# Stores of a tile on two DMA queues: SyncE's and ScalarE's by turns

**Profiler page.** How to read it: one execution, slowest core, us unless ns; L and a number is a source line. 1 busy time by engine, 2 the same in 40 slices (tenths; PEclk the granted TensorE clock), 3 DMA queues, 4 the chain that set the end, 5 groups by cost and what they waited for, 6 DMA issues and landing times.

```text
span 688.0 us, 7951 instructions
## 1 busy us (share of the span) xinstructions
PE 551.6 (80%) x2784; PEld 258.7 (38%) x2784; DVE 583.5 (85%) x624; ACT 35.8 (5%) x65; POOL 0.7 (0%) x6
## 2 busy tenths in 40 slices
PE   5688788787888878788787888878888787887874
PEld 3243343443434333343343434334343333433332
DVE  3688889888898888989888898888989888898886
ACT  2000010000001000010000100000010000100000
POOL 0000000000000000000000000000000000000000
PEclk9989999999999999999999999999999999999999
DMA  8999999999999999999999999999999999999898
GB/s 362 412 430 426 426 428 423 425 424 425 409 434 415 411 425 400 432 412 410 430 401 426 396 431 418 409 427 395 433 413 412 429 397 428 409 421 418 361 429 373
DMA packets 28952, 285.33 MB, mean 415 GB/s; under 512 B 3216, under 2 KB 3216, under 8 KB 6160
## 3 DMA queue, kind: packets, MB, share of 16 engines
q1 hardware_dynamic: 26784, 269.50, 93.7%
q10 hardware_dynamic: 2160, 15.73, 5.4%
HBM read 25.17 MB, written 260.05 MB: 415 GB/s over the span
## 4 chain that ended last, share of the span: by engine, by line
PE 42%; DVE 27%; issue 25%; DMA 5%; DVEq 1%; SPq 0%
PE products L227 37%; DVE staging L269 23%; PE products L189 5%; DVE staging L272 4%; DMA out<-staging 4%; DMA x_sb<-x 1%; DVEq L253 1%; DVEq L94 0%; SPq L146 0%
## 5 line engine op out<-in xcount | busy, mean ns | idle before, releaser
L269 DVE TENSOR_TENSOR staging<-products,x_sb 128x1024 f32<-128x1024 f32 (+7 forms) x368 | 565.4, 1544 | 98.7 <-PE products L227 89.2
L227 PE MATMUL products<-w_sb,left 64*128 64x384 f32 (+4 forms) x2528 | 519.5, 524 | 123.9 <-DVE staging L272 97.3
L227 PEld LDWEIGHTS products<-w_sb,left 64*128 64x128 f32 x2528 | 229.7, 186 | 395.8 <-DVE staging L272 203.6
L164 ACT COPY left<-products 128x512 f32<-128x512 f32 x64 | 34.6, 588 | 602.9 <-PE products L189 602.9
L272 DVE TENSOR_TENSOR staging<-products,x_sb 128x64 f32<-128x64 f32 x256 | 53.7, 215 | 0.0
L189 PE MATMUL products<-ident,x_sb 128*128 128x128 f32 x256 | 36.4, 289 | 5.9 <-DMA x_sb<-x 5.9
L189 PEld LDWEIGHTS products<-ident,x_sb 128*128 128x128 f32 x256 | 29.0, 146 | 26.9 <-issue 26.9
L164 ACT ACT_TABLE_LOAD x1 | 1.3, 1283 | 0.8 <-PEq L302 0.8
L157 POOL TENSOR_SCALAR_AFFINE_SELECT ident<-ident 128x128 f32<-128x128 f32 x1 | 0.3, 292 | 0.1
L155 POOL MEMSET ident<- 128x128 f32 x1 | 0.2, 204 | 0.3 <-POOLq L302 0.3
L302 POOL MEMSET const-bfloat16-1.0<- 128x1 bf16 x1 | 0.1, 101 | 0.0
## 6 DMA issues: line engine op xcount, KB each, us to landing
out<-staging SPq DMA_DIRECT2D x16, 1952.0 KB, 8.7
out<-staging SPq DMA_DIRECT2D x16, 1824.0 KB, 9.0
out<-staging SPq DMA_DIRECT2D x16, 1728.0 KB, 7.9
out<-staging SPq DMA_DIRECT2D x16, 1696.0 KB, 9.4
out<-staging SPq DMA_DIRECT2D x16, 1568.0 KB, 9.6
out<-staging SPq DMA_DIRECT2D x16, 1440.0 KB, 9.0
out<-staging SPq DMA_DIRECT2D x16, 1312.0 KB, 8.6
out<-staging SPq DMA_DIRECT2D x16, 1216.0 KB, 9.0
```

The lines of the kernel that those rows point to most:

```text
L164: nc.scalar.copy(left[buf][:, b * BATCH:(b + 1) * BATCH, :].rearrange("p m b -> p (m b)"), bank).then_inc(left_set, 1)
L227: done = nc.tensor.matmul(products[slot][:, bank, half, at * E:(at + size_here) * E], left[buf][rows, m, :], w_sb[rows, col:col + size_her ...
L269: done = nc.vector.tensor_tensor(dst, products[slot][:, 0:len(banks), :, at * E:(at + size) * E], right, ALU.mult)
```

**Old kernel.**

- time, median of 3 (lowest to highest): 689.38 us (688.24 to 689.71)
- profiled execution: its own time, span: 690.01 us, 688.0 us
- busy: TensorE, VectorE, ScalarE: 80%, 85%, 5%
- DMA, whole span: 415 GB/s; SyncE's queue 93.7%, ScalarE's 5.4% of the 16 engines' time
- VectorE's waits: for TensorE: 89.2 us in 110 waits
- VectorE's waits: for a store: 6.6 us in one wait
- store 0 (1952 KB), issue to landing: median of the 16 tiles 8.7 us; first tile 18.1 us
- stores 1 and 3 of the first tile: 1824 KB in 18.3 us, 1568 KB in 18.6 us
- one issue by ScalarE: 0.34 to 0.39 us

**Computes.**

```python
IDX_I, IDX_J = PAIRS[:, 0], PAIRS[:, 1]        # itertools.combinations(range(32), 2)
xi = x[:, IDX_I]
xj = x[:, IDX_J]
out = jnp.einsum('bpe,pfe->bpf', xi, W) * xj
```

**Modification.** In every tile the stores with even numbers are issued by SyncE, as before, and those with odd numbers (1, 3, 5, 7, 9) by ScalarE, each after the same wait for VectorE. On ScalarE they stand in the order of the steps, between the load of the next x and the copies, and its program of the last tile, which returned at once before, now issues stores.

```diff
+        def store(eng, t, c):
+            a, b = first_pair(2 * STORES[c][0]), first_pair(2 * STORES[c][-1] + 2)
+            at = place(a)
+            eng.wait_ge(drained, t * NSTEP + STORE_END[c] + 1)
+            eng.dma_start(out_rows[bass.ds(t * P, P), a * E:b * E],
+                          staging[:, at * E:(at + b - a) * E]).then_inc(stored[c], 16)
...
             def tile(t, turn, buf, first, last):
-                for c, couples in enumerate(STORES):
...
+                for c in range(0, len(STORES), 2):
+                    store(sp, t, c)
...
+                if not last:
+                    if not first:
+
+                        act.wait_ge(drained, t * NSTEP)
+                    nc.scalar.dma_start(x_sb[1 - buf][:, :], x_rows[bass.ds((t + 1) * P, P), :]).then_inc(x_in[1 - buf], 16)
+                for k in range(NSTEP):
+                    for b in FLIPS.get(k, ()):
+                        if not last:
+                            copy_left(t + 1, 1 - buf, b, flip_bank(b, (buf + k) % 2))
+                    for c in range(1, len(STORES), 2):
+                        if STORE_END[c] == k:
+                            store(act, t, c)
```

**Predicted.** The prediction took VectorE and TensorE to bound the steady state, with one store wait in the first tile. It summed 689.4 + 7 + 2 = 698.4 us and predicted 698.5 us, range 691 to 713.

**Effect.** The edit cost 1.4% of the run time.

The kernel now takes 698.83 us (median of 4, 698.39 to 699.24); the kernel before, timed beside it, takes 689.55 us (688.24 to 690.19). The ratio is 1.0137, 95% interval 1.0119 to 1.0155: slower by 9.3 us.

What follows compares the result with a forecast made beforehand.

Steps and rivals of the forecast that it cites:

- What bounds the kernel: Steady state: VectorE and TensorE bound the kernel; VectorE's only wait for a store is 6.62 us, in the first tile.
- The price of the passed bytes: First tile: stores 1 and 3 pass store 0, costing 4.5 and up to 3.9 us; VectorE's wait grows 4.5 to 8.4.
- How two queues share: Later tiles: store 1 joins with perhaps 2.5 us of store 0 left; halved rate lands store 0 near 11.2 us.
- Two microseconds for small stalls in later tiles: Later tiles: store 0 lands just in time, 11.2 against 11.4 us; small stalls in some tiles add 2 us in all.
- ScalarE's issues counted as nothing: ScalarE: its store issues, 0.4 us each, precede its copies by little and were counted as no cost.
- The other side: Two queues keep the engines busier than 94%, the first stall even goes: 684 us; chance of faster by over 0.2%: 0.09.
- The two terms: Added to 689.4 us: 7 us for the longer first-tile wait and 2 us for small stalls in later tiles.

**Why the prediction was right: the bytes that pass one late store.**

**Main cause.** Slower by 9.3 us was forecast as 9, by the cause that was found. In the first tile the store of group 0 stands in SyncE's queue behind 8 MB of weights, and VectorE can't begin group 4 until it has landed. The change moves the stores of groups 1 and 3 to a second queue, which the same 16 DMA engines serve beside the first, so that 3.47 MB issued later land earlier. The store of group 0 lands 25.9 us after its issue in place of 18.1 us, and VectorE's only wait for a store grows from 6.62 to 14.44 us. With the first tile's stores alone put back on SyncE the kernel took 689.67 us, the time of before (689.86 us); with two queues in the first tile alone it took 697.88 us. The second queue by itself does no such harm: with the store of group 0 alone moved to it, away from behind the weights, the kernel took 689.25 us.

**What bounds the kernel.** Said was that VectorE and TensorE do, except at that one wait. Right as far as the waits go: in both kernels VectorE waits for a store once, the tiles behind the first take 41.6 us each, and the lag of the kernel after is 7.90 us at the second tile and 7.60 us at the last. What was not said is that the DMA engines are close behind: between 340 and 640 us they are busy all the time in both kernels, share 1.00 at 416 GB/s.

**The price of the passed bytes.** It was worked out as bytes over the 415 GB/s that all engines move: 4.5 us for the store of group 1 and up to 3.9 us for that of group 3, together 4.5 to 8.4 us, taken as 7. Right, and near the upper end: the wait grew by 7.82 us, at 415 GB/s throughout (one profiled execution each; the same wait varied by 1.6 us between two executions whose first tiles are issued alike). By the medians, the store of group 1 moved alone cost 4.8 us, and the first tile's other moved stores added 3.3 us.

**How two queues share.** For the later tiles it was assumed that two busy queues get half each. In the first tile the second queue got less, counted from issue to landing: the store of group 1 moved 1.87 MB in 11.9 us, 157 GB/s or 38% of the whole, that of group 3 1.61 MB in 13.2 us, 122 GB/s. The sum of the first tile didn't need the share, only that both stores were through before the store of group 0. The Trainium skill, "DMA: Bandwidth & Descriptors", section "Queues, rings and completion order", says that each DMA engine takes turns between the queues that have work, packet by packet. The trace agrees that a late queue isn't held back by an earlier one; no row here shows the single turns.

**Two microseconds for small stalls in later tiles.** This term failed: after the first tile VectorE waits for no store, so it is 0. In every tile the store of group 0 was thought to land just in time, 11.2 us after its issue against 11.4 us to spare: 8.7 us as before, and 2.5 us for sharing with the store of group 1. The 2.5 us was worked out from no row. The median landing is 6.7 us, because neither part held. The 8.7 us contained a backlog from the start, which the long stall cleared: from 44 to 62 us the DMA share is 0.76, against 1.01 before. And sharing cost this store nothing between 340 and 640 us: with two queues in the first tile alone it took 6.7 us there too. In the second tile sharing did cost something, 8.2 us with two queues against 6.7 with one; why it costs nothing later is open. Where the stall was short (with the first tile's stores alone put back on SyncE), a backlog met two queues in the second tile, and one such wait did appear, 3.2 us in the profiled execution, and in no other tile.

**ScalarE's issues counted as nothing.** Right: TensorE's waits for its copies grew by at most 3.0 us in all (from 15.4 to 17.2 + 1.2 us), and the tiles take no longer.

**The other side.** Named was that two queues could keep the 16 engines busier than 94%, at 684 us. They don't: 416 GB/s before and after, in the tiles between 340 and 640 us. The Trainium skill, in the same page's section "Issuing engines are not separate DMA queues", says that issuing from several engines saves only the time of the issue. The trace agrees on the rate. What the second queue changed here is the order of landing. The 94% was misread, too: it is the share of SyncE's queue alone, and with the 5.4% of ScalarE's the engines were busy 99% of the span before, so there was next to nothing to win.

The two terms were 7 and 2, the forecast 9.1 us over the 689.4 us of before. Measured are 9.3 us between medians and 8.5 us between the profiled spans. Of those, 7.8 us are the wait and 0.9 us is the end behind the last drain, which varies between 5.8 and 6.7 us whoever issues the last tile's stores; 0.3 us at the start and -0.6 us of small differences make up the rest. That the forecast came within 0.4 us of the measured median is therefore luck in part: the 2 us that didn't come were made up by 0.8 us more of the wait and by the end, which nobody forecast.

**What to carry to other kernels.**

Before splitting transfers over two queues, look for the transfer that something waits for, and ask which later ones will now be served beside it: here each that was through before it delayed it by about its bytes over the rate of all engines. A single queue kept the order in which the data was needed, and with the DMA engines full that order was worth more than a second issuer. To see whether they are full, add up the shares of all queues. A wait that comes once, at the start, can be the whole effect of a change made in every tile; the shift between the two timelines at the second and at the last tile tells the two apart at once.

**What the runs showed of the hardware.**

Queues fed at nearly the full rate keep for long what was left waiting at the start: 300 us later the same store still landed after 6.7, 8.1 or 10.5 us in different runs at the same 416 GB/s, longest in the run whose tiles began earliest. In the kernel before it shrank by only 0.2 us a tile of 41.6 us (9.5 us in the fourth tile, 7.5 us in the fifteenth); with two queues and the long stall it stood at 6.7 to 6.8 us from the fourth tile to the fifteenth.

TensorE stood idle for 13.8 us in the long wait, and its granted clock fell to the lower level, 0.50 (1.2 GHz), as the first matmuls behind the wait and the stretch from 36 to 44 us of the kernel after show:

```profile
43.53 5.72 PE L234 MATMUL products<-w_sb,left 64*128 64x512 f32 x16 [13.79 <-DVE staging L276]
```

```profile
36.00:44.00 8.00, 0.47 (x2) 0.47 (x4) 1.75 (x2) 0.00 (x0) 0.00 (x0) 0.50 1.00 429
```

The change adds no cost by that. In the kernel before the clock fell as well, to 0.50 from 34 to 40 us, after 6.0 us of idling, and the same 16 matmuls took 5.97 us. Nor does the low clock show in VectorE's time: from the start of group 4 to the next tile's first drain it took 25.8 us in the first tile of the kernel after (42.25 to 68.05 us), and 25.8 us in a later tile of the kernel before at a granted clock of 1.00 (367.17 to 392.96 us).
